# An attention and FFN kernel: FFN weight in two fp16 parts, early units on both row halves, per-head products in two pieces

## The chip, the core and the metric

The kernel runs on one core of a Trainium2 chip. The metric is the device time of one execution in microseconds (us), as the median of several runs; one more execution was profiled.

## What is computed

```python
def _L0_attn_ref(x, w_q, w_k, w_v, w_o):           # x: layer-normalised, B=4, S=2048, D=256
    q, k, v = x @ w_q.T, x @ w_k.T, x @ w_v.T      # 16 heads of 16
    scores = jnp.einsum('bqhd,bkhd->bhqk', q, k) * 16 ** (-0.5)
    out = jnp.einsum('bhqk,bkhd->bqhd', jax.nn.softmax(scores, axis=-1), v)
    return out.reshape(B, S, D) @ w_o.T
def _L0_ffn_ref(x, weight, bias, delta_w, delta_act):
    x_q = mxfp4_pseudo_quant(x, delta_act)         # blocks of 32 rounded to 4-bit values times a scale
    w_q = mxfp4_pseudo_quant(weight, delta_w.reshape(-1, 1))
    return jnp.einsum('bsd,od->bso', x_q, w_q) + bias
xn = _layernorm(x)
return x + _L0_attn_ref(xn, ...) + _L0_ffn_ref(xn, ...)
```

## The kernel before

Five instruction streams are written out by hand, one for each engine, and joined by semaphores; nothing schedules them but the order of the code. TensorE (PE) multiplies, VectorE (DVE) takes row maxima, ScalarE (ACT) takes exponentials and copies PSUM to SBUF, GpSimd (POOL) does elementwise work on SBUF, SyncE (SP) issues every DMA.

**The prologue** runs over 16 chunks n of 512 tokens. For a chunk, PE projects queries and keys (`project`, L812, four banks j of six matmuls of 512 columns; `take_off`, L819) and values (`project_values`, L830), and turns the next chunk (`transpose_x`, L787). ACT and DVE split the results in two fp16 parts, and SP stores them (`store_part`, L389) to DRAM, from where heads load them as operands. ACT's `high(n, j)` waits until the store of chunk n-1 of the same j has landed. Beside that DVE prepares the FFN weight (`weight0` to `weight3`) and the scale of the output weight (`out_amax`, `out_scales`, `low_out`), for which SP stores 128 values of 4 bytes, waits for them to land, and loads them as 128 rows (`spread_amax`, L360 and L362, at n == 2, j == 2). DVE clears four strips of `kop` with a memset of 32 x 2048 (L1252) in chunks 0 to 3.

From chunk 5 on (`FILL_CHUNK`) each chunk also holds four early **units** (`fill`, L834): a unit is two matmuls of 512 columns (`row_product`, L847) whose 1024 columns DVE reduces to a row maximum (`take_fill`, L1197). There are 44 of them. Both matmuls take operands at partitions 64 to 111, loaded by `load_row_operands` at j == 0 of chunk 4 (slot 0); the same data at partitions 0 to 47 comes with `load_score_operands` at j == 2. In `fill`, PE waits for the first (`s_lm`).

**The main loop** runs over 64 heads g, each with 16 steps t. In a step, PE issues scores (t,0), maxima, scores (t,1), maxima, first half of the value product (`values`, L925), scores (t,2), maxima, scores (t,3), maxima, second half. A score matmul (L964, partitions 0 to 49) and a maxima matmul (L847, partitions 64 to 111, for a later head) stand next to each other. ACT takes one exponential for each score bank (L751, four a step), DVE one reduction for each two maxima matmuls (two a step). `maxima` has two pairs of PSUM banks, `ps_m[:, p]`.

Scores share a **ring** of three PSUM banks (`ps_s`, `ring_plan`) with four kinds of small work, each at one place of a head: the turn of the quantised tile (`turn_tile`, after scores (2,1)), the quantised product (`quantised_product`, after (4,1), L943, six matmuls of 256 columns), the turn of the shifts (L861, after (11,1)), and from head 16 on the output product (`out_product`, after (13,1), L952, six matmuls of 256 columns). A ring use waits until ACT has emptied the use three before it. ACT copies each result right behind the exponential of (t,1): `f_qT` (L758), `f_quant` (L762), `shift_rows` (L688), `f_first` (L769). At t = 1 it copies the finished head (`copy_values`, L741). POOL adds `f_quant` and `f_first` to the residual (L593, L596, L623), prepares the shifts (`split_shift`) and quantises the next tile (`quantise`).

At step 4 DVE also takes a small reciprocal (`INVERSE_T`, L1277).

Of the kernel before, what the change touches and what calls it, by code (L numbers as in the profile page):

```python
# [10 lines left out]
I32 = mybir.dt.int32  # L11
# [51 lines left out]
TILE_TURN, QUANT, SHIFT_TURN, OUT = (2, 1), (4, 1), (11, 1), (13, 1)  # L63


def ring_plan():

    uses = []
    for g in range(NG):
        for t in range(KB):  # L70
            for j in range(NJ):
                uses.append((g, "score", t, j))
                for at, what in ((TILE_TURN, "tile"), (QUANT, "quant")):
                    if (t, j) == at:
                        uses.append((g, what, 0, 0))
                if (t, j) == SHIFT_TURN and g < NG - 1:
                    uses.append((g, "shift", 0, 0))
                if (t, j) == OUT and g >= H:
                    uses.append((g, "out", 0, 0))
# [6 lines left out]
def build(nc, x, w_rows, woT, weight, bias, delta_w, delta_act, out):  # L86
# [9 lines left out]
    with ExitStack() as ctx:  # L96
# [38 lines left out]
        w_parts = sb("w_parts", [P, 3, KK, D], BF16)  # L135
# [33 lines left out]
        f_quant = sb("f_quant", [P, D])  # L169
        f_first = sb("f_first", [P, D])  # L170
# [50 lines left out]
        def sum_bank(g, what):  # L221
            return ps_s[:, RING[g, what, 0, 0][0], 0:D]
# [23 lines left out]
        s_wt = sem("w_transposed")  # L246
        s_wp = sem("w_parts_ready")
# [17 lines left out]
        s_lm = [sem(f"row_operands_loaded{s}") for s in range(SLOTS)]  # L265
        s_ms = sem("row_scores_ready")
# [29 lines left out]
        s_xoe = sem("out_product_copied")  # L296
        s_xe = sem("out_tile_ready")
# [22 lines left out]
        def ring_wait(pe, g, what, t, j):  # L320
# [9 lines left out]
            elif kind == "quant":  # L330
                pe.wait_ge(s_qe, user + 1)
            elif kind == "shift":
                pe.wait_ge(s_she, user + 2)
            else:
                pe.wait_ge(s_xoe, user - H + 1)
# [6 lines left out]
        def _(sp):  # L342
# [14 lines left out]
            def spread_amax():  # L357

                sp.wait_ge(s_oa, 1)
                sp.dma_start(o_amax_dram.rearrange("(p a) -> p a", a=1), o_amax[:]).then_inc(s_oas, 16)  # L360
                sp.wait_ge(s_oas, 16)
# [35 lines left out]
            for n in range(NCH):  # L397
# [4 lines left out]
                for j in range(4):  # L402
# [4 lines left out]
                    if n >= CPB and (n - CPB) % 2 == 0 and early < SLOTS:  # L407
                        if early == 0 and j == 0:
                            for part in range(4):
                                sp.wait_ge(s_pst[part], 16 * CPB)  # L410
                            sp.wait_ge(s_ones, SLOTS)
# [34 lines left out]
            def head(g):  # L446
                u, last = g % SLOTS, g >= NG - SLOTS
                if g < NG - 1:
                    follows = tile_of(g + 1)
                    sp.wait_ge(s_fb, 2 * g)  # L450
# [52 lines left out]
        def _(pool):  # L503
# [27 lines left out]
            for n in range(2, NCH):  # L531
                normalise(n)

# [54 lines left out]
            def head(g):  # L588
# [733 lines left out]
```

## Time and profile before

| | us |
|---|---|
| median of 3 runs (2654.88, 2657.39, 2657.46) | 2657.39 |
| profiled execution, its own time | 2655.31 |
| its span in the trace | 2653.3 |
| PE busy | 2600.7 (98%) |
| DVE busy | 2451.9 (92%) |
| ACT busy | 2423.1 (91%) |
| POOL busy | 923.1 (35%) |

The profiled execution is 2.1 us under the median. Busy time is a union of instruction times; neighbours on one engine overlap a little, so an exponential that is shown with 597 ns can follow the one before after less than that. The span has a prologue of about 213 us, 64 heads, and a tail of about 27 us in which the last batch is projected and stored.

### The profile page before, as it was taken

The page shows a single profiled execution, that of the slowest core. Times are in us where ns is not written, and L with a number is a line of the kernel's source. Part 1 is how long each engine was busy: PE and PEld are TensorE (multiplying, and loading weights), DVE is VectorE, ACT ScalarE, POOL GpSimd, SP SyncE. Part 2 cuts the span into 40 slices and gives each one's busy share as a digit, 9 for nine tenths or more (in the row PEclk, how much of TensorE's full clock was granted, in tenths as well). Part 3 has the DMA queues.
Part 4 walks back from the last instruction along what each step waited for, and adds up shares of the span by engine and source line. Part 5 has one row for each costly group of instructions (what it writes and reads, how often), then busy time and mean ns, then how long its engine had stood idle before and what let it go on. Part 6 is the DMA issues. An engine that isn't in the chain of part 4 may idle for free.

```text
span 2653.3 us, 64707 instructions
## 1 busy us (share of the span) xinstructions
PE 2600.7 (98%) x26480; PEld 733.7 (28%) x26480; DVE 2451.9 (92%) x2399; ACT 2423.1 (91%) x4622; POOL 923.1 (35%) x1620
## 2 busy tenths in 40 slices
PE   6999999999999999999999999999999999999998
PEld 4552222222222222222222222222222222222223
DVE  6778999999999999999999999999999999999971
ACT  5558999999999999999999999999999999999995
POOL 2113332333223433443344334432443234324441
PEclk9999999999999999999999999999999999999999
DMA  4641011101111111111111111111111111122111
GB/s 131 176 126 37 24 34 32 34 22 32 33 34 35 37 42 46 37 37 42 46 39 35 42 46 41 33 42 46 42 32 42 50 50 40 50 50 50 41 25 49
DMA packets 127231, 124.98 MB, mean 47 GB/s; under 512 B 42748, under 2 KB 109820, under 8 KB 126456
## 3 DMA queue, kind: packets, MB, share of 16 engines
q1 hardware_dynamic: 126936, 120.86, 17.0%
q8 instruction: 208, 3.41, 0.6%
q14 instruction: 87, 0.71, 0.1%
HBM read 85.66 MB, written 34.46 MB: 45 GB/s over the span
## 4 chain that ended last, share of the span: by engine, by line
PE 93%; ACT 4%; DMA 1%; DVE 1%; issue 0%; POOL 0%; SPq 0%; POOLq 0%; DVEq 0%; ACTq 0%
PE ps_o L925 42%; PE ps_s L964 38%; PE ps_s L812 3%; PE ps_m L847 3%; ACT probs L751 3%; PE ps_s L943 2%; ACT o_raw L741 1%; PE ps_s L952 1%; PE ps_m L830 1%; PE ps_s L935 1%; DMA parts<-split 0%; PE ps_s L819 0%; PE ps_m L1018 0%; PE ps_s L861 0%; PE ps_m L787 0%
## 5 line engine op out<-in xcount | busy, mean ns | idle before, releaser
L1197 DVE TENSOR_REDUCE maxes<-ps_m 128x1 f32<-128x1024 f32 x2048 | 2343.8, 1212 | 103.5 <-PE ps_m L847 100.6
L751 ACT ACTIVATE probs<-ps_s 128x512 f32<-128x512 f32 x4096 | 2215.8, 596 | 96.7 <-PE ps_s L964 65.0
L925 PE MATMUL ps_o<-probs,vall 128*17 128x256 f32 x16384 | 1272.2, 385 | 0.0
L847 PE MATMUL ps_m<-kop,qop 48*128 48x512 f16 x4096 | 1256.2, 382 | 3.9 <-DVE maxes L1197 3.8
L964 PE MATMUL ps_s<-qop,kop 50*128 50x512 f16 x4096 | 1246.8, 382 | 12.7 <-ACT probs L751 9.9
L964 PEld LDWEIGHTS ps_s<-qop,kop 50*128 50x128 f16 x4096 | 253.9, 93 | 905.2 <-ACT probs L751 761.4
L925 PEld LDWEIGHTS ps_o<-probs,vall 128*17 128x17 f32 x16384 | 280.1, 95 | 758.5 <-issue 383.9
L847 PEld LDWEIGHTS ps_m<-kop,qop 48*128 48x128 f16 x4096 | 241.4, 94 | 42.4 <-DVE maxes L1197 33.2
L540 POOL TENSOR_TENSOR row_rise<-maxes 128x16 f32<-128x16 f32 x64 | 13.9, 217 | 650.1 <-DVE maxes L1197 650.1
L596 POOL TENSOR_TENSOR f_sum<-f_sum,f_quant 128x256 f32<-128x256 f32 x48 | 34.8, 725 | 569.0 <-ACT f_quant L762 569.0
L812 PE MATMUL ps_s<-a_tail,w_split 128*128 128x512 f16 x384 | 94.5, 383 | 5.9 <-DVE a_tail L1123 4.5
L670 ACT ACTIVATE split<-ps_s 128x512 f16<-128x512 f32 x64 | 38.2, 597 | 60.8 <-PE ps_s L812 53.4
L596 POOL TENSOR_TENSOR y_tail<-f_sum,f_quant 128x256 f32<-128x256 f32 x16 | 11.6, 725 | 219.9 <-ACT f_quant L762 219.9
L520 POOL TENSOR_SCALAR a_tail<-probs,params 128x256 f32<-128x256 f32 x64 | 34.6, 554 | 143.5 <-DVE params L1110 136.3
L571 POOL TENSOR_SCALAR f_c<-f_c 128x256 f32<-128x256 f32 x64 | 69.6, 1088 | 0.0
L573 POOL TENSOR_SCALAR f_c<-f_c 128x256 f32<-128x256 f32 x64 | 68.3, 1068 | 0.0
L574 POOL TENSOR_SCALAR f_c<-f_c 128x256 f32<-128x256 f32 x64 | 68.3, 1068 | 0.0
L943 PE MATMUL ps_s<-w_parts,f_qT 128*128 128x256 bf16 x384 | 53.0, 274 | 0.0
L812 PEld LDWEIGHTS ps_s<-a_tail,w_split 128*128 128x128 f16 x384 | 34.6, 98 | 52.2 <-issue 13.9
L741 ACT ACTIVATE o_raw<-ps_o 128x512 f32<-128x512 f32 x64 | 38.2, 597 | 11.6 <-PE ps_o L925 11.5
L568 POOL TENSOR_TENSOR f_c<-f_c 128x256 f32<-128x256 f32 x64 | 46.6, 728 | 5.3
L570 POOL TENSOR_TENSOR f_c<-f_c 128x256 f32<-128x256 f32 x64 | 46.7, 729 | 5.0
(146 smaller groups left out, 1182.7 us busy)
## 6 DMA issues: line engine op xcount, KB each, us to landing
qop<-parts SPq DMA_DIRECT2D x384, 64.0 KB, 2.4
kop<-parts SPq DMA_DIRECT2D x384, 64.0 KB, 2.4
parts<-split SPq DMA_DIRECT2D x64, 256.0 KB, 2.2
probs<-x SPq DMA_DIRECT2D x16, 512.0 KB, 4.1
f_x<-x SPq DMA_DIRECT2D x64, 128.0 KB, 2.2
attn<-o_raw SPq DMA_DIRECT2D x252, 32.0 KB, 1.7
a_raw<-attn SPq DMA_DIRECT2D x48, 128.0 KB
a_inv<-inverses SPq DMA_DIRECT2D x96, 64.0 KB
```

The source lines that it names most:

```text
L570: pool.tensor_tensor(f_c4[:], f_c4[:], f_c2[:], ALU.subtract).then_inc(s_fp, 1)
L571: pool.tensor_scalar(f_c2[:], f_c2[:], HALF_STEP, -HALF_STEP, ALU.add, ALU.add).then_inc(s_fp, 1)
L573: pool.tensor_scalar(f_c4[:], f_c4[:], ONE_STEP, -ONE_STEP, ALU.add, ALU.add).then_inc(s_fp, 1)
L574: pool.tensor_scalar(f_c6[:], f_c6[:], TWO_STEP, -TWO_STEP, ALU.add, ALU.add).then_inc(s_fp, 1)
L741: act.activation(o_raw[:], ps_o[:], ACT.Copy).then_inc(s_or, 1)
L751: act.activation(probs[:, (KB * g + t) % PROBS, j], score_bank(g, t, j), ACT.Exp, scale=SCALE).then_inc(s_pr, 1)
L812: mm = pe.matmul(projection_bank(n, j), w_split[:, w, k, j * P:(j + 1) * P], xT[:, n % 2, xp, k], start=(i == 0), stop=(i == len(products) ...
L847: mm = pe.matmul(bank, qop[MAX_ROW:MAX_ROW + KR, s, tile * P:(tile + 1) * P], kop[MAX_ROW:MAX_ROW + KR, s, (2 * p + c) * QC:(2 * p + c + 1 ...
L925: mm = pe.matmul(ps_o[32 * j:32 * j + VE, cols], value_rows(g, t), probs[:, (KB * g + t) % PROBS, j, cols], start=(t == 0 and half == 0), ...
L943: mm = pe.matmul(sum_bank(g, "quant"), f_qT[:, k], w_parts[:, w, k], start=(k == 0 and w == 0), stop=(k == KK - 1 and w == 2))
L964: pe.matmul(score_bank(g, t, j), kop[0:KS, u, t * P:(t + 1) * P], qop[0:KS, u, j * QC:(j + 1) * QC], start=True, stop=True).then_inc(s_sc, 1)
L1197: dve.tensor_reduce(maxes[:, par, tile, p:p + 1], ps_m[:, bank], AX.XY, ALU.max).then_inc(s_mx, 1)
```

## The change

- **FFN weight.** `w_parts` has two fp16 parts in place of three bf16 parts, with a scale for each row (`wp_scale`, made in `weight3`); ACT's copy `f_qT` multiplies the scale in.
- **Quantised and output products.** Each is cut along the contraction (k = 0, 1). `QUANT` is after (4,1) and (7,1), two matmuls each; `OUT` is after (12,1) and (14,1), three matmuls each. Every piece has a ring use, a copy by ACT and an add by POOL of its own, so four copies a head where there were two.
- **Early units.** In `fill`, the first matmul of a unit now takes its operands at partitions 0 to 47, the second at 64 to 111. PE therefore also waits for `s_ld` of the slot, and DVE for both matmuls.
- **Prologue work.** The memsets of `kop` go from DVE to POOL, behind `normalise(2)` to `normalise(5)`. `out_amax` goes from chunk 1 to 4, its store from (2,2) to (5,2), its load from (2,2) to (6,2), `out_scales` and ACT's `wo_split` from chunk 3 to 7, `low_out` from 4 to 8.

```diff
-TILE_TURN, QUANT, SHIFT_TURN, OUT = (2, 1), (4, 1), (11, 1), (13, 1)
+TILE_TURN, SHIFT_TURN = (2, 1), (11, 1)
+QUANT, OUT = ((4, 1), (7, 1)), ((12, 1), (14, 1))
...
-        w_parts = sb("w_parts", [P, 3, KK, D], BF16)
+        w_parts = sb("w_parts", [P, 2, KK, D], F16)
...
                         if j == 0:
+                            sp.wait_ge(s_ones, early + 1)
                             load_row_operands(early, early)
                         if j == 2:
                             load_score_operands(early, early)
-                    if n == 2 and j == 2:
+                    if (n, j) == (FILL_CHUNK, 2):
+                        store_amax()
+                    if (n, j) == (FILL_CHUNK + 1, 2):
                         spread_amax()
...
                 normalise(n)
+                if n < 2 + SLOTS:
+                    pool.wait_ge(s_xn, TC * (n + 1))
+                    pool.memset(kop[32:MAX_ROW, n - 2], SHIFT_UNIT).then_inc(s_ones, 1)
...
-                    pool.wait_ge(s_xoe, f + 1)
-                    pool.tensor_tensor(o_tile[:], f_sum[:], f_first[:], ALU.add).then_inc(s_xe, 1)
+                    pool.wait_ge(s_fb, 3 * (g + 1))
+                    pool.wait_ge(s_xoe, KK * f + 1)
+                    pool.tensor_tensor(f_sum[:], f_sum[:], f_first[:, 0], ALU.add).then_inc(s_xs, 1)
+                    pool.wait_ge(s_xs, f + 1)
+                    pool.wait_ge(s_xoe, KK * (f + 1))
+                    pool.tensor_tensor(o_tile[:], f_sum[:], f_first[:, 1], ALU.add).then_inc(s_xe, 1)
...
-                            act.activation(f_qT[:], tile_bank(g), ACT.Copy).then_inc(s_fqT, 1)
-                        if (t, j) == QUANT:
-                            act.wait_ge(s_xq, g + 1)
-                            act.wait_ge(s_fb, 2 * g)
-                            act.activation(f_quant[:], sum_bank(g, "quant"), ACT.Copy).then_inc(s_qe, 1)
+                            act.activation(f_qT[:], tile_bank(g), ACT.Copy, scale=wp_scale[:, 1:2]).then_inc(s_fqT, 1)
+                        if (t, j) in QUANT:
+                            k = QUANT.index((t, j))
+                            act.wait_ge(s_xq, KK * g + k + 1)
+                            act.wait_ge(s_fb, 3 * g)
+                            act.activation(f_quant[:, k], sum_bank(g, "quant", k), ACT.Copy).then_inc(s_qe, 1)
...
                     pe.wait_ge(s_lm[tau // KB], LOAD)
+                    pe.wait_ge(s_ld[tau // KB], LOAD)
...
-                    row_product(ps_m[:, 0, c], tau // KB, tau % KB, p, c)
+                    row_product(ps_m[:, 0, c], tau // KB, tau % KB, p, c, MAX_ROW * c)
...
-                for k in range(KK):
-                    for w in range(3):
-                        mm = pe.matmul(sum_bank(g, "quant"), f_qT[:, k], w_parts[:, w, k],
-                                       start=(k == 0 and w == 0), stop=(k == KK - 1 and w == 2))
+                for w in range(2):
+                    mm = pe.matmul(sum_bank(g, "quant", k), f_qT[:, k], w_parts[:, w, k], start=(w == 0), stop=(w == 1))
...
-                products = [(k, a, w) for k in range(KK) for a, w in ((0, 0), (0, 1), (1, 0))]
+                products = [(0, 0), (0, 1), (1, 0)]
...
-                if n < SLOTS:
-                    dve.memset(kop[32:MAX_ROW, n], SHIFT_UNIT).then_inc(s_ones, 1)
                 if n == 1:
-                    out_amax()
                     weight0()
                     weight1()
```

On PE, in head 0 of the main loop, this stood around step 4 (`qop,kop` at L964 are scores, L847 maxima, `probs,vall` values, `w_parts,f_qT` the quantised product):

```order
281 L847 MATMUL ps_m<-kop,qop 128x512
282 L943 MATMUL ps_s<-w_parts,f_qT 128x256 x6
283 L925 MATMUL ps_o<-probs,vall 17x256 x4
284 L964 MATMUL ps_s<-qop,kop 128x512
285 L847 MATMUL ps_m<-kop,qop 128x512
```

And this stands there now, at step 4 and again at step 7:

```order
281 L875 MATMUL ps_m<-kop,qop 128x512
282 L972 MATMUL ps_s<-w_parts,f_qT 128x256 x2
283 L955 MATMUL ps_o<-probs,vall 17x256 x4
...
312 L875 MATMUL ps_m<-kop,qop 128x512
313 L972 MATMUL ps_s<-w_parts,f_qT 128x256 x2
314 L955 MATMUL ps_o<-probs,vall 17x256 x4
```

One block of six matmuls between a maxima and a value product became two blocks of two, three steps apart.

On SP, in chunks 2 to 5 of the prologue before (`parts<-split` are the stores of chunks, `probs<-x` loads of x, the `qop` and `kop` rows the loads for the units and heads, first the row operands, then the score operands):

```order
16 L389 DMA parts<-split 128x2x512 x2
17 L360 DMA out_weight_amax<-o_amax 128x1
18 L362 DMA o_amaxes<-out_weight_amax 128x128
19 L389 DMA parts<-split 128x2x512 x2
...
23 L370 DMA qop<-parts 16x2048 x3
24 L370 DMA kop<-parts 16x2048 x3
25 L389 DMA parts<-split 128x2x512 x2
26 L370 DMA qop<-parts 16x2048 x3
27 L370 DMA kop<-parts 16x2048 x3
```

And now:

```order
20 L381 DMA qop<-parts 16x2048 x3
21 L381 DMA kop<-parts 16x2048 x3
22 L400 DMA parts<-split 128x2x512 x2
23 L381 DMA qop<-parts 16x2048 x3
24 L381 DMA kop<-parts 16x2048 x3
25 L400 DMA parts<-split 128x2x512 x2
26 L352 DMA probs<-x 128x4x256
27 L400 DMA parts<-split 128x2x512 x2
28 L368 DMA out_weight_amax<-o_amax 128x1
29 L400 DMA parts<-split 128x2x512 x2
```

The store of 4-byte values moved from ahead of the operand loads to behind them, and its load is no longer the next instruction.

## Rows read from the trace of the kernel before

**Rows 1.** The page: chain that ended last, by engine; groups of instructions.

```profile
PE 93%; ACT 4%; DMA 1%; DVE 1%; issue 0%; POOL 0%; SPq 0%; POOLq 0%; DVEq 0%; ACTq 0%
...
L762 ACT ACTIVATE f_quant<-ps_s 128x256 f32<-128x256 f32 x64 | 24.6, 384 | 0.0
...
L769 ACT ACTIVATE f_first<-ps_s,o_scale 128x256 f32<-128x256 f32 x48 | 22.7, 473 | 0.0
```

**Rows 2.** One line's instructions (L741, once a head), heads 2-16 and 18-58.

```profile
L741 ACT ACTIVATE o_raw<-ps_o x15: 597/597/597, 294.2 to 816.0; 128x512 f32<-128x512 f32 x15
...
L741 ACT ACTIVATE o_raw<-ps_o x41: 597/597/598, 891.6 to 2404.0; 128x512 f32<-128x512 f32 x41
```

**Rows 3.** Timeline of PE, steps 4 and 5: start, length, instruction.

```profile
1237.61 0.39 PE L964 MATMUL ps_s<-qop,kop 50*128 50x512 f16 x1
1237.61 0.39 PE L847 MATMUL ps_m<-kop,qop 48*128 48x512 f16 x1
1237.83 0.38 PE L964 MATMUL ps_s<-qop,kop 50*128 50x512 f16 x1
...
1238.15 0.83 PE L943 MATMUL ps_s<-w_parts,f_qT 128*128 128x256 bf16 x6
1238.90 0.63 PE L925 MATMUL ps_o<-probs,vall 128*17 128x256 f32 x8
...
1240.56 0.39 PE L964 MATMUL ps_s<-qop,kop 50*128 50x512 f16 x1
...
1242.74 0.39 PE L964 MATMUL ps_s<-qop,kop 50*128 50x512 f16 x1
```

**Rows 4.** Timeline of PE, steps 11 and 12.

```profile
1216.12 0.39 PE L964 MATMUL ps_s<-qop,kop 50*128 50x512 f16 x1
...
1218.56 0.39 PE L964 MATMUL ps_s<-qop,kop 50*128 50x512 f16 x1
```

**Rows 5.** Timeline of DVE, steps 4 to 12.

```profile
1203.47 0.24 DVE L1277 RECIPROCAL o_recip<-o_sum 128x16 f32<-128x16 f32 x1
...
1203.63 19.25 DVE L1197 TENSOR_REDUCE maxes<-ps_m 128x1 f32<-128x1024 f32 x17
```

**Rows 6.** Timeline of ACT, steps 1 and 2, where it is behind: four exponentials.

```profile
1232.41 2.06 ACT L751 ACTIVATE probs<-ps_s 128x512 f32<-128x512 f32 x4
```

**Rows 7.** Timeline of PE, chunk 11: an early unit, then the next work.

```profile
160.09 0.60 PE L847 MATMUL ps_m<-kop,qop 48*128 48x512 f16 x2
160.62 1.47 PE L812 MATMUL ps_s<-a_tail,w_split 128*128 128x512 f16 x6
```

**Rows 8.** One line's instructions (L1116, once a chunk), chunks with early units.

```profile
L1116 DVE TENSOR_REDUCE probs<-a_tail x9: 1207/1209/1211, 86.4 to 183.5; 128x32 f32<-128x1024 f32 x9
```

**Rows 9.** Waits of ACT, 40 to 90 us (total, times, longest); DVE in chunks 3, 4.

```profile
ACT split L670 <- DMA parts<-split: 7.3, 2, 4.1
...
61.67 1.21 DVE L1116 TENSOR_REDUCE probs<-a_tail 128x32 f32<-128x1024 f32 x1
...
74.82 1.21 DVE L1116 TENSOR_REDUCE probs<-a_tail 128x32 f32<-128x1024 f32 x1
```

**Rows 10.** DMA issues (count, KB each, us to landing); the four memsets on DVE.

```profile
kop<-parts SPq DMA_DIRECT2D x6, 64.0 KB, 3.4
...
out_weight_amax<-o_amax SPq DMA_DIRECT2D x1, 0.5 KB, 8.9
...
L1252 DVE MEMSET kop<- x4: 1765/1765/1765, 30.0 to 63.4; 32x2048 f16 x4
```

**Rows 11.** Timeline of SP and PE, the score operands and the first unit.

```profile
77.30 2.90 SPq L370 DMA_DIRECT2D kop<-parts  x3
...
77.23 0.60 PE L847 MATMUL ps_m<-kop,qop 48*128 48x512 f16 x2
```

**Rows 12.** Stretches: busy us of PE, PEld, DVE, ACT, POOL; clock, DMA share.

```profile
66.10:69.40 3.30, 3.30 (x14) 1.51 (x12) 3.16 (x7) 3.19 (x8) 0.00 (x0) 0.60 0.56 192
213.00:223.00 10.00, 8.39 (x43) 1.67 (x45) 8.10 (x8) 7.37 (x14) 6.89 (x9) 0.53 0.06 16
```

More of the change, by code:

```diff
@@ L72, in ring_plan @@
                 uses.append((g, "score", t, j))
-                for at, what in ((TILE_TURN, "tile"), (QUANT, "quant")):
-                    if (t, j) == at:
-                        uses.append((g, what, 0, 0))
+                if (t, j) == TILE_TURN:
+                    uses.append((g, "tile", 0, 0))
+                if (t, j) in QUANT:
+                    uses.append((g, "quant", QUANT.index((t, j)), 0))
                 if (t, j) == SHIFT_TURN and g < NG - 1:
                     uses.append((g, "shift", 0, 0))
-                if (t, j) == OUT and g >= H:
-                    uses.append((g, "out", 0, 0))
+                if (t, j) in OUT and g >= H:
+                    uses.append((g, "out", OUT.index((t, j)), 0))
     return {use: (n % BANKS, uses[n - BANKS] if n >= BANKS else None) for n, use in enumerate(uses)}
@@ L219, in value_rows, with sum_bank @@
             return vall[:, g // H * KB + t, g % H]
-        def sum_bank(g, what):
-            return ps_s[:, RING[g, what, 0, 0][0], 0:D]
+        def sum_bank(g, what, k):
+            return ps_s[:, RING[g, what, k, 0][0], 0:D]
         s_const = sem("consts_ready")
@@ L842, in fill, with row_product @@
                 for c in range(2):
[L843 to L848 removed]
+                    row_product(ps_m[:, 0, c], tau // KB, tau % KB, p, c, MAX_ROW * c)
+            def row_product(bank, s, tile, p, c, top):
+                mm = pe.matmul(bank, qop[top:top + KR, s, tile * P:(tile + 1) * P],
+                               kop[top:top + KR, s, (2 * p + c) * QC:(2 * p + c + 1) * QC],
                                start=True, stop=True)
[L850 removed]
+                if top == 0:
+                    mm.then_inc(s_ml, 1)
+                elif c == 1:
                     mm.then_inc(s_ms, 1)
@@ L985, in head @@
                         transpose_shift(g + 1)
-                    if (t, 1) == OUT and g >= H:
-                        out_product(g)
+                    if (t, 1) in OUT and g >= H:
+                        out_product(g, OUT.index((t, 1)))
                     if t == 2 and g:
@@ L1201, in take_fill @@
                 unit = FILL_UNITS * (n - FILL_CHUNK) + i
+                dve.wait_ge(s_ml, unit + 1)
                 take_max(unit, unit // 2 // KB % 2, unit // 2 % KB, unit % 2, 0)
@@ L1259, in _ @@
                 if n == FILL_CHUNK - 2:
-                    out_scales()
                     weight3()
                 if n == FILL_CHUNK - 1:
+                    out_amax()
+                if n == FILL_CHUNK + 2:
+                    out_scales()
+                if n == FILL_CHUNK + 3:
                     low_out()
```

88 lines of the change are left out of this document (54 added, 34 removed).

## The prediction

> **What bounds the kernel now.** I read the chain of waits first: PE holds 93% of the way back from the end [rows 1]. A busy PE is no proof, so I looked at how long a head takes and what its steps are made of. Heads 2 to 16 take (816.0 - 294.2) / 14 = 37.27 us, heads 18 to 58 (2404.0 - 891.6) / 40 = 37.81 us [rows 2]. In the timeline a plain step of PE takes 1242.74 - 1240.56 = 2.18 us, and the step with the quantised product 1240.56 - 1237.61 = 2.95 us, 0.76 more [rows 3]; its six matmuls stand between 1238.15 and 1238.90, 0.75 us, so PE's own work is all of the difference. The output product is of the same shape and number, and I give it the same 0.76. The step that turns the shifts takes 1218.56 - 1216.12 = 2.44 us, 0.25 more than a plain one [rows 4]; there PE has hardly any work, and what is paid is the ring: the scores two places on wait for one exponential more.
>
> DVE is a second bound of nearly the same size. Seventeen reductions in a row take 19.25 us [rows 5]: less the last one's full 1.21 us, 16 follow each other at 1.13 us, 2.26 us a step, 0.08 more than a plain step of PE. With the reciprocal, which adds some 0.17 us [rows 5], DVE needs 16 x 2.26 + 0.17 = 36.33 us a head. So it stands still for 37.81 - 36.33 = 1.48 us a head, and 0.94 us in the early heads. PE can run ahead of DVE only by its two bank pairs. I call L the time by which DVE is behind: a plain step adds 0.08, a long one takes its excess off, below zero DVE idles, above a limit PE waits. With a limit of 0.37 this ledger gives back both head times, 37.27 and 37.81: PE waits for DVE about 0.23 us a head in steps 8 to 10 (0.46 in early heads, 8 to 10 and 14 to 0) and DVE idles at steps 1, 2, 4 and 13. PE's work alone is thus 37.81 - 0.23 = 37.58 us in a late head and 37.27 - 0.46 = 36.81 us in an early one.
>
> **The pieces in a head.** Of six matmuls in 0.75 us, each may cost 0.125 us, or 256 columns at 2.4 GHz (0.107 us, the clock being granted in full) and a fixed 0.11 us at the border to the next kind of work. The second fits better with a unit of the prologue: two matmuls of 512 columns, 0.427 us at that clock, take 160.62 - 160.09 = 0.53 us, a fixed 0.10 [rows 7]. So a quantised piece of two costs 0.21 + 0.11 = 0.33 us, an output piece of three 0.32 + 0.11 = 0.43 to 0.44 us; by the first reading 0.25 and 0.375. Both are above the 0.25 us of the ring wait [rows 4], which then hides beside them. PE's work is 37.58 - 2 x 0.76 + 2 x 0.33 + 2 x 0.44 = 37.60 us in a late head: two matmuls fewer, two borders more, nothing gained by itself. What is gained is the wait for DVE. Ledger of a late head: L 0.07 before step 4, 0.19 us idle there, the reciprocal lifts it to 0.17, then 0.31 at step 6, 0.06 after step 7, 0.27 at step 10, 0.09 after 11, idle 0.28 at 12, 0.30 at 14, 0.28 at 1, 0.22 at 2. L never comes to its limit, so PE never waits, and the head takes 36.33 + 1.26 = 37.59 us, 0.22 less. An early head has no output product: PE's work is 36.81 - 0.76 + 0.66 = 36.71 us, the limit is reached for 0.1 us between steps 15 and 0, and the head takes 36.81 us, 0.46 less. Sum: 43 late heads x 0.22 = 9.5, 15 early ones x 0.46 = 6.9, head 0 another 0.4, and nothing in the last five, where DVE has little left to do: **-16.8 us**. By the matmul price without a border it would be 0.16 x 2 + 0.13 = about 0.3 us a late head more.
>
> The page "TensorE: Matmul & The Clock Gate" of the Trainium skill (section "Wait — 56ns, not 53.3ns?") has warm matmuls start every N / 2.4 GHz + 2.5 ns, 109 ns for 256 columns; six would be 0.66 us, and the row has 0.75 [rows 3]. By the page alone a piece would cost 0.22 or 0.33 us.
>
> What hides: ACT's two extra copies (384 and 473 ns [rows 1]). Where ACT is behind, four exponentials take 2.06 us and so follow each other every (2.06 - 0.60) / 3 = 0.49 us [rows 6]; the four of a plain step are 1.96 us of its 2.18, and a step with a piece is 0.33 to 0.44 us longer, so 1.96 + 0.38 or 0.47 fits. The scale operand makes f_qT longer, by the difference of those two rows 0.09 us; scores (2,2) arrive later than the copy ends, so I take 0 (if not, 64 x 0.09 = 5.8 us). POOL adds 1.45 us a head and is busy for a third of the span; its second add comes at step 7, ahead of the shifts, which wait for maxima until step 9. In the tail the last add ends about 3 us later and POOL's multiplication behind it with it, which the last rows of DMA cover.
>
> **The early units.** The two matmuls of a unit follow each other now, 0.53 us with the border [rows 7]. On different row halves, score and maxima matmuls start together (both at 1237.61) and the next pair 0.22 us later [rows 3]. A unit then costs 0.53 - 0.22 = 0.31 us. A chunk with units takes (183.5 - 86.4) / 8 = 12.14 us [rows 8], which is PE's own work; DVE has a reduction, a low part, the parameters and the amax of 1.21 us [rows 8] behind the third unit; I take it that it still ends before PE asks for the bank again. 44 x 0.22 = **-9.7 us**, and the chunk goes to 11.3 us.
>
> **The stall of chunks 3 and 4.** The store of 4-byte values takes 8.9 us to land [rows 10]; SP waits for it, and the stores of chunk 2 stand around and behind it. ACT waits twice for them, 7.3 us in all, the longer wait 4.1 [rows 9], and PE's clock falls to 1.2 GHz for most of 3.3 us (granted share 0.60) [rows 12]. PE's work without units is 12.14 - 4 x 0.53 = 10.0 us a chunk, 10.2 with small waits; chunk 4 took 74.82 - 61.67 = 13.15 us [rows 9] and chunks 1 to 3 (63.4 - 30.0) / 3 = 11.1 us [rows 10], by memset starts. DVE also loses its 1.77 us memsets there [rows 10]; on POOL, busy 923.1 us of the span, they cost nothing. 3 x 0.9 + 3.0 = **-5.7 us** (bounds -3 and -7).
>
> **The new wait.** PE reaches the first unit at 77.23, and the score operands, which it now needs, are issued until 77.30 + 2.90 = 80.20, and a load lands 3.4 us after its issue begins, of which 0.4 is issue [rows 10, 11]: some 82 to 83 us. They are issued behind the store of (4,2), which ends with chunk 4 in either kernel, so the distance of about 5 us stays, whatever chunks 2 to 4 take. Queued behind it on PE are the transposes of chunk 6 and three projections. If the jam in the issue (2.90 against 1.43 us for three) goes, it is 3 us. I take 4.7, and for a clock that falls after it, 3.3 us at half speed as in [rows 12], 1.7: **+6.4 us** (bounds 3 and 10, the latter with a half clock as long as that at 213 us [rows 12]).
>
> The 4-byte store still jams the queue 8.5 us, now behind the store of (5,2). ACT wants that in chunk 6 some 7 us on, so it waits 2 us where it waited 3.2 (7.3 - 4.1), and PE about 1; SP no longer waits behind it. In chunk 7, ACT's wo_split waits for DVE's out_scales, which stand behind the last reduction: about 1 us in chunk 8. **+2 us** (bounds 0 and 5).
>
> **Sum.** -16.8 - 9.7 - 5.7 + 6.4 + 2 = -23.8 us. Against the profiled execution's 2655.3 that is 2631.5; it lay 2.1 us under the median, so against the median 2633.6. I take **2632.5 us**.
>
> **Rivals.**
> 1. *The prologue gives nothing* (0.17). The wait at the first unit, with 10 us of half clock, and the jam in chunk 6 eat what the units give, or the unit's matmuls don't overlap: -16.8 + 0 gives 2639 to 2641. For: the two waits of [rows 9] came from this very store. Against: they were 7.3 us in all.
> 2. *A piece costs ACT's copy* (0.14). A turn of shifts costs 0.25 us where PE has little to do, the length of ACT's copy there as well. Then pieces cost 0.38 and 0.47 us: a late head 37.74, an early one 36.95: -3 - 5 - 7 = -15, 2641. Against: the six matmuls account for 0.75 of 0.76 us.
> 3. *The ring and the copy add up* (0.04). Each piece holds a bank through exponential, copy and wait, 0.25 + 0.38 or 0.47, so 0.65 us on average. Late heads take 37.58 - 1.52 + 2.6 = 38.66, +0.85 x 43 = +37; early ones about +0.1 each; with the prologue's -7 that is **2686 us, slower**. The kernel is slower than before from 0.48 us a piece on. Against: the ring wait runs beside PE's own work.
> 4. *A border costs nothing* (0.03). Pieces at 0.22 and 0.33 us give late heads 37.16: 20 us below my forecast, 2612. Against: both rows that show a border.
>
> **How the numbers follow.** Forecast 0.62, rivals as given. The range reaches from 2620 (a shorter new wait, pieces at 0.25 and 0.375) to 2645 (rivals 1 and 2): 0.05 or so above, as much below, and the middle holds the rest. A measurement of this kernel can tell about 0.2%, 5.3 us, from no change: slower is rival 3, 0.04; same 0.03, from the far side of rivals 1 and 2; faster 0.93.
>
> **What would show it.** Heads of 36.8 and 37.6 us; steps 4 and 7 of 2.52 us, 12 and 14 of 2.63; no DVE wait of PE at 8 to 10; two matmuls of a unit starting together and chunks of 11.3 us; PE idle for 4 to 5 us at the first unit; ACT waiting for a store in chunk 6 and not in 3 or 4. It is wrong if steps with a piece are longer than 2.7 us, or if chunks stay at 12 us.

## The result and the profile after

| | before | after |
|---|---|---|
| median of 4 runs | 2656.14 (2654.34 to 2657.46) | 2628.40 (2627.33 to 2629.20) |
| profiled execution | 2655.31 | 2629.20 |
| its span | 2653.3 | 2627.4 |

The ratio is 0.9895 (0.9883 to 0.9908): 27.7 us faster by the medians, 26.1 us by the two profiled executions. The forecast was 2632.5 us, so the direction was right and the time 4.1 us lower than forecast, within the range.

The page of the kernel after, busy time and chain of waits:

```profile
PE 2570.1 (98%) x26352; PEld 706.6 (27%) x26352; DVE 2450.7 (93%) x2399; ACT 2458.1 (94%) x4734; POOL 1015.1 (39%) x1736
...
PE 90%; ACT 8%; DVE 1%; issue 1%; DMA 0%; POOL 0%; SPq 0%; POOLq 0%; DVEq 0%; ACTq 0%
```

PE still leads the chain. It is busy for 30.6 us less (2600.7 before). ACT is busy for 35.0 us more (2423.1 before), by its second copies, and the kernel is faster all the same.

**A head.** The copy of the finished head, once a head, for the heads of [rows 2]:

```profile
L765 ACT ACTIVATE o_raw<-ps_o x15: 598/598/599, 284.6 to 800.4; 128x512 f32<-128x512 f32 x15
...
L765 ACT ACTIVATE o_raw<-ps_o x41: 597/598/598, 875.6 to 2378.6; 128x512 f32<-128x512 f32 x41
```

Early heads take (800.4 - 284.6) / 14 = 36.84 us (37.27 before), late ones (2378.6 - 875.6) / 40 = 37.57 us (37.81 before). The timeline of PE in the kernel after (start, length): an output piece in step 12 with the starts of steps 13 and 14, and further on a quantised piece in step 4 and the start of step 5:

```profile
1200.25 0.39 PE L992 MATMUL ps_s<-qop,kop 50*128 50x512 f16 x1
...
1200.79 0.50 PE L980 MATMUL ps_s<-wo_split,a_split 128*128 128x256 f16 x3
1201.22 0.63 PE L955 MATMUL ps_o<-probs,vall 128*17 128x256 f32 x8
...
1202.87 0.39 PE L992 MATMUL ps_s<-qop,kop 50*128 50x512 f16 x1
...
1205.06 0.39 PE L992 MATMUL ps_s<-qop,kop 50*128 50x512 f16 x1
...
1219.41 0.39 PE L992 MATMUL ps_s<-qop,kop 50*128 50x512 f16 x1
...
1219.95 0.39 PE L972 MATMUL ps_s<-w_parts,f_qT 128*128 128x256 f16 x2
1220.27 0.63 PE L955 MATMUL ps_o<-probs,vall 128*17 128x256 f32 x8
...
1221.92 0.39 PE L992 MATMUL ps_s<-qop,kop 50*128 50x512 f16 x1
```

Step 12 takes 1202.87 - 1200.25 = 2.62 us, the plain step 13 behind it 2.19, step 4 1221.92 - 1219.41 = 2.51. The steps before were 2.95 [rows 3]. From the first matmul of a piece to the value product behind it are 0.32 us for two matmuls and 0.43 us for three: as forecast, 0.107 us each and 0.11 once. The page "TensorE: Matmul & The Clock Gate" of the Trainium skill (section "Wait — 56ns, not 53.3ns?") has a warm matmul start every N / 2.4 GHz + 2.5 ns, which makes an estimate of 109 ns for 256 columns, so 0.22 and 0.33 us; the rows measure 0.10 more each, and the rows decide.

What the pieces were to remove is PE's wait for DVE in steps 8 to 10. It can be seen in step 9, before and then after (a score matmul, the maxima matmul that should start with it, and the start of step 10):

```profile
1211.59 0.39 PE L964 MATMUL ps_s<-qop,kop 50*128 50x512 f16 x1
1211.72 0.37 PE L847 MATMUL ps_m<-kop,qop 48*128 48x512 f16 x1
...
1213.89 0.39 PE L964 MATMUL ps_s<-qop,kop 50*128 50x512 f16 x1
```

```profile
1231.00 0.39 PE L992 MATMUL ps_s<-qop,kop 50*128 50x512 f16 x1
1231.01 0.39 PE L875 MATMUL ps_m<-kop,qop 48*128 48x512 f16 x1
...
1233.19 0.39 PE L992 MATMUL ps_s<-qop,kop 50*128 50x512 f16 x1
```

Before, the maxima matmul comes 0.13 us late and step 9 takes 2.30 us; after, 0.01 us and 2.19 us. Over the late heads steps 8 to 10 took 2.26, 2.30 and 2.22 us before, on average DVE's own pace of 2.26 [rows 5], and take 2.19 us each after.

Waits in the stretch of the late heads (875 to 2378 us), of before and then of after:

```profile
DVE maxes L1197 <- PE ps_m L847: 43.9, 120, 0.5
```

```profile
DVE maxes L1236 <- PE ps_m L875: 24.1, 120, 0.2
```

DVE stands still three times a head in both, but for 0.20 us a time instead of 0.37: work that had been bunched behind one step of 2.95 us is spread.

**The prologue.** One row of the table is the time from the first weight load of a chunk's projections to that of the next; the last one ends with the first exponential of the main loop, which comes at 213.7 us before and at 204.3 us after.

| chunk | before | after |
|---|---|---|
| 0 | 11.21 | 12.79 |
| 1 to 4 | 10.31, 11.65, 11.37, 13.72 | 10.31, 9.57, 9.88, 9.54 |
| 5 | 12.24 | 16.71 |
| 6 to 14 | 12.14 each | 11.29 to 11.34 |
| 15 | 16.65 | 16.23 |

The timeline of PE in the kernel after, the first units, then one of chunk 11:

```profile
71.05 0.38 PE L846 MATMUL ps_s<-split,minus_unit 128*128 128x512 f16 x1
75.00 0.39 PE L875 MATMUL ps_m<-kop,qop 48*128 48x512 f16 x2 [3.57 <-DMA kop<-parts]
75.32 1.05 PE L814 MATMUL ps_m<-identf,a_tail 128*128 128x128 f32 x4
76.17 2.77 PE L839 MATMUL ps_s<-a_tail,w_split 128*128 128x512 f16 x6
...
159.56 0.39 PE L875 MATMUL ps_m<-kop,qop 48*128 48x512 f16 x2
159.88 1.47 PE L839 MATMUL ps_s<-a_tail,w_split 128*128 128x512 f16 x6
```

A unit takes 159.88 - 159.56 = 0.32 us, 0.53 before [rows 7]. PE waits 3.57 us for the score operands, and behind that wait six projections take 2.77 us instead of 1.47, since the clock has fallen. Two stretches of the kernel after, the first around that, the second around the start of the main loop, which answers to the second of [rows 12]:

```profile
72.00:84.00 12.00, 9.00 (x45) 4.77 (x46) 5.51 (x13) 4.38 (x9) 0.00 (x0) 0.86 0.40 116
...
205.00:216.00 11.00, 9.74 (x53) 1.73 (x52) 8.13 (x7) 7.21 (x15) 5.78 (x7) 0.53 0.02 6
```

The granted share of 0.86 over 12 us is 3.4 us at 1.2 GHz. Waits of the kernel after from 60 to 110 us, then its issues of SP and its DMA landings around them:

```profile
ACT split L694 <- DMA parts<-split: 2.0, 2, 1.2
```

```profile
71.46 1.35 SPq L381 DMA_DIRECT2D kop<-parts  x3
```

```profile
out_weight_amax<-o_amax SPq DMA_DIRECT2D x1, 0.5 KB, 9.2
```

ACT's 7.3 us of waits [rows 9] have become 2.0, though the store of 4-byte values still takes 9.2 us (8.9 before) in its new place; PE waits for nothing there. The jam in the issue of the score operands is gone, 1.35 us instead of 2.90 [rows 11].

### The profile page after: what moved, and what is told of

It reads as the page before. It is cut to its first block, busy times and chain, and to the rows that moved or that the text cites. A ratio compares the mean times of both kernels' runs of the same rounds, so it can differ in the third digit from the quotient of the medians.

```text
span 2627.4 us, 65063 instructions
## 1 busy us (share of the span) xinstructions
PE 2570.1 (98%) x26352; PEld 706.6 (27%) x26352; DVE 2450.7 (93%) x2399; ACT 2458.1 (94%) x4734; POOL 1015.1 (39%) x1736
## 4 chain that ended last, share of the span: by engine, by line
PE 90%; ACT 8%; DVE 1%; issue 1%; DMA 0%; POOL 0%; SPq 0%; POOLq 0%; DVEq 0%; ACTq 0%
PE ps_o L955 41%; PE ps_s L992 37%; ACT probs L776 6%; PE ps_s L839 3%; PE ps_s L980 2%; PE ps_s L972 2%; ACT o_raw L765 1%; PE ps_m L857 1%; PE ps_m L875 1%; PE ps_s L965 1%; PE ps_m L1046 0%; PE ps_s L846 0%; PE ps_s L891 0%; PE ps_m L814 0%; PE ps_o L814 0%
## 5 line engine op out<-in xcount | busy, mean ns | idle before, releaser
L776 ACT ACTIVATE probs<-ps_s 128x512 f32<-128x512 f32 x4096 | 2218.1, 596 | 44.7 <-PE ps_s L992 16.8
L613 POOL TENSOR_TENSOR f_sum<-f_sum,f_quant 128x256 f32<-128x256 f32 x64 | 46.8, 731 | 757.9 <-ACT f_quant L788 757.9
L875 PEld LDWEIGHTS ps_m<-kop,qop 48*128 48x128 f16 x4096 | 250.8, 94 | 42.6 <-DVE maxes L1236 30.1
L616 POOL TENSOR_TENSOR f_sum<-f_sum,f_quant 128x256 f32<-128x256 f32 x48 | 35.1, 731 | 295.7 <-ACT f_quant L788 295.7
L972 PE MATMUL ps_s<-w_parts,f_qT 128*128 128x256 f16 x256 | 50.2, 278 | 0.0
L788 ACT ACTIVATE f_quant<-ps_s 128x256 f32<-128x256 f32 x128 | 50.2, 392 | 0.0
L585 POOL TENSOR_TENSOR f_c<-f_c 128x256 f32<-128x256 f32 x64 | 46.6, 729 | 5.3
```

The costliest lines, as they stand in the source:

```text
L776: act.activation(probs[:, (KB * g + t) % PROBS, j], score_bank(g, t, j), ACT.Exp, scale=SCALE).then_inc(s_pr, 1)
L875: mm = pe.matmul(bank, qop[top:top + KR, s, tile * P:(tile + 1) * P], kop[top:top + KR, s, (2 * p + c) * QC:(2 * p + c + 1) * QC], start=T ...
L972: mm = pe.matmul(sum_bank(g, "quant", k), f_qT[:, k], w_parts[:, w, k], start=(w == 0), stop=(w == 1))
```

## The experiments

Ten kernels, each timed beside the kernel before. "Against before" is the difference of the medians of the two; for the kernel after it is -27.7 us. Where only a part changes, the trace times of that part say more than the medians, and both are given. The edits are shown in their main lines; the counts of semaphores that go with them are left out, and so are `weight3` and the scale of `f_qT` where the weight has three parts again.

### Both products whole again

Theory: a border costs 0.11 us, a matmul of 256 columns 0.107, and the rest of a head follows from the lag of DVE. The kernel after, with the quantised product whole at step 4 (four matmuls), the output product whole at step 13 (six), and one copy and one add for each.

```diff
-QUANT, OUT = ((4, 1), (7, 1)), ((12, 1), (14, 1))
+QUANT, OUT = ((4, 1),), ((13, 1),)
...
-                for w in range(2):
-                    mm = pe.matmul(sum_bank(g, "quant", k), f_qT[:, k], w_parts[:, w, k], start=(w == 0), stop=(w == 1))
+                for k in range(KK):
+                    for w in range(2):
+                        mm = pe.matmul(sum_bank(g, "quant", 0), f_qT[:, k], w_parts[:, w, k],
+                                       start=(k == 0 and w == 0), stop=(k == KK - 1 and w == 1))
```

> The changed kernel with the products in one piece each again, at steps 4 and 13, but the weight still in two parts (four matmuls, then six). Theory (PE's own work and the ledger of DVE's lag): step 4 takes 2.19 + 0.54 = 2.73 us, step 13 2.95 us; late heads have 37.36 us of PE work and 0.2 us of waits for DVE, so 37.59 us, no more than the 37.58 of the changed kernel; early heads 37.05 us against its 36.84. In all +2 to +3 us, some 2631. Rival (the fine pieces are what frees the late heads): late heads go back to 37.7 to 37.8 us, +5 to +10 us, 2634 to 2639.

Measured: 2631.30 us, ratio 0.9910 (0.9894 to 0.9927), -23.8 against before. Its timeline of PE, the two products:

```profile
1204.76 0.83 PE L976 MATMUL ps_s<-wo_split,a_split 128*128 128x256 f16 x6
1205.51 0.63 PE L949 MATMUL ps_o<-probs,vall 128*17 128x256 f32 x8
```

```profile
1221.62 0.61 PE L967 MATMUL ps_s<-w_parts,f_qT 128*128 128x256 f16 x4
1222.16 0.63 PE L949 MATMUL ps_o<-probs,vall 128*17 128x256 f32 x8
```

Six matmuls take 0.75 us, four 0.54. With 0.43 for three and 0.32 for two, four sizes lie on one line: 0.107 us a matmul and 0.11 once. Early heads take 37.06 us, late ones 37.59, and steps 8 to 10 are 2.26, 2.30 and 2.22 us as before: the wait for DVE is back. So the head times of the forecast's ledger hold, but they have an outcome that the prediction did not spell out: **in late heads the pieces as a whole gain almost nothing** (37.59 to 37.57), and the 0.22 us come from the two matmuls that the FFN weight of two parts saves.

### Only the output product whole

From there the cheapest version can be named: the quantised pieces cure the wait for DVE at steps 8 to 10, while the second output border only costs. The kernel after, with `OUT = ((13, 1),)` alone.

```diff
-QUANT, OUT = ((4, 1), (7, 1)), ((12, 1), (14, 1))
+QUANT, OUT = ((4, 1), (7, 1)), ((13, 1),)
```

> The changed kernel with the output product alone in one piece of six matmuls again, at step 13. Theory: one border less, 0.11 us, and the two quantised pieces keep PE from waiting for DVE: late heads 37.48 us (37.58 now), early heads unchanged at 36.84. 48 heads x 0.1 = -4.7 us, some 2624. Rival (two pieces of output are better than one): late heads 37.6 to 37.8 us, +0 to +10 us.

Measured: 2622.70 us, 0.9875 (0.9860 to 0.9889), -32.4 against before. Its copies of finished heads:

```profile
L762 ACT ACTIVATE o_raw<-ps_o x41: 597/598/598, 875.1 to 2373.8; 128x512 f32<-128x512 f32 x41
```

Late heads take (2373.8 - 875.1) / 40 = 37.47 us, 0.11 less than in the kernel after, exactly one border; steps 8 to 10 are 2.19 us. The main loop takes 2390.6 us against 2395.9. **Cutting the output product was a loss of about 5 us.**

### The first units on one row half

Theory for chunk 5: the wait is for the score operands, not for anything that the units do. The kernel after, with the units of chunk 5 on the upper half (as before the change), and PE's wait for the score operands moved to chunk 6; DVE's count of finished lower matmuls moves with it.

```diff
                     pe.wait_ge(s_lm[tau // KB], LOAD)
+                if n == FILL_CHUNK + 1 and i == 0:
+                    pe.wait_ge(s_ld[0], LOAD)
+                if unit and p == 0 and tau % KB == 0:
                     pe.wait_ge(s_ld[tau // KB], LOAD)
...
-                    row_product(ps_m[:, 0, c], tau // KB, tau % KB, p, c, MAX_ROW * c)
+                    row_product(ps_m[:, 0, c], tau // KB, tau % KB, p, c, MAX_ROW if n == FILL_CHUNK else MAX_ROW * c)
```

> The changed kernel, but the four units of chunk 5 take both matmuls from partitions 64 to 111, as before, so PE waits for the score operands only in chunk 6. Theory: the 3.6 us wait and the half clock after it go, chunk 5 takes 12.1 us in place of 16.7: -4.6 us, some 2624. Rival (the wait only moves, to chunk 6 or to the jam of the 4-byte store): total change under 2 us.

Measured: 2622.68 us, 0.9874 (0.9859 to 0.9889), -32.4 against before. Its timeline of PE at the first unit:

```profile
70.25 0.60 PE L878 MATMUL ps_m<-kop,qop 48*128 48x512 f16 x2 [0.45 <-DMA kop<-parts]
70.79 0.66 PE L814 MATMUL ps_m<-identf,a_tail 128*128 128x128 f32 x4
71.28 1.46 PE L839 MATMUL ps_s<-a_tail,w_split 128*128 128x512 f16 x6
```

The wait is 0.45 us instead of 3.57, and the projections behind it run at full clock. Chunk 5 takes 12.75 us instead of 16.71 (12.1 was expected; 0.45 us of the rest is this wait, for the row operands), and chunks 6 to 14 are as in the kernel after. The first exponential comes at 198.7 us instead of 204.3; 4.0 of that is chunk 5, and 1.6 is chunk 0, which the last section tells of. By the medians it is 4.7 us against the kernel after.

### Both improvements together

The kernel after with the two edits above, output product whole and units of chunk 5 on the upper half:

```diff
-QUANT, OUT = ((4, 1), (7, 1)), ((12, 1), (14, 1))
+QUANT, OUT = ((4, 1), (7, 1)), ((13, 1),)
...
-                    row_product(ps_m[:, 0, c], tau // KB, tau % KB, p, c, MAX_ROW * c)
+                    row_product(ps_m[:, 0, c], tau // KB, tau % KB, p, c, MAX_ROW if n == FILL_CHUNK else MAX_ROW * c)
```

> Output product in one piece and the first four units on one half, together. Theory: the two gains lie in different stages and add up, -4.7 - 4.6 = -9.3 us, some 2619. Rival (a shorter prologue meets another wait): less than the sum, 2622 or more.

Measured: 2617.98 us, 0.9857 (0.9842 to 0.9872), -37.1 against before. Late heads 37.47 us, chunk 5 12.48 us, first exponential at 197.9 us, main loop 2391.0 us. The two gains add up: by "against before" it is 9.4 us under the kernel after, and this version beats both kernels.

### All units on one row half

What are the two row halves worth? The kernel after, with both matmuls of every unit at partitions 64 to 111, and without the wait for the score operands.

```diff
-                    pe.wait_ge(s_ld[tau // KB], LOAD)
...
-                    row_product(ps_m[:, 0, c], tau // KB, tau % KB, p, c, MAX_ROW * c)
+                    row_product(ps_m[:, 0, c], tau // KB, tau % KB, p, c, MAX_ROW)
...
-                dve.wait_ge(s_ml, unit + 1)
```

> The changed kernel with both matmuls of every early unit at partitions 64 to 111 again and no wait for the score operands. Theory (the halves overlap, 0.22 us a unit): chunks 6 to 15 take 12.14 us again (+0.85 x 10), chunk 5 12.1 in place of 16.7 (-4.6): +4 us, some 2632. Rival (chunks were shortened by DVE's lighter load, not by the halves): chunks 6 to 15 stay at 11.3, -4 to -5 us, 2624.

Measured: 2630.25 us, 0.9908 (0.9895 to 0.9922), -24.4 against before. The row of DVE that answers to [rows 8]:

```profile
L1154 DVE TENSOR_REDUCE probs<-a_tail x9: 1207/1209/1210, 92.5 to 189.4; 128x32 f32<-128x1024 f32 x9
```

(189.4 - 92.5) / 8 = 12.11 us a chunk, and by the weight loads 12.14, the value of before. Chunk 5 is 12.43 us. Against it the kernel after gains 8.0 us in chunks 6 to 15 and loses 16.71 - 12.43 = 4.3 us in chunk 5: a net of 3.7 us, and 3.4 by the first exponential (207.7 and 204.3 us).

### Three parts of the weight, in pieces

Pieces without the saved matmuls: the kernel after with three bf16 parts, so that a quantised piece has three matmuls.

```diff
-        w_parts = sb("w_parts", [P, 2, KK, D], F16)
+        w_parts = sb("w_parts", [P, 3, KK, D], BF16)
...
-                for w in range(2):
-                    mm = pe.matmul(sum_bank(g, "quant", k), f_qT[:, k], w_parts[:, w, k], start=(w == 0), stop=(w == 1))
+                for w in range(3):
+                    mm = pe.matmul(sum_bank(g, "quant", k), f_qT[:, k], w_parts[:, w, k], start=(w == 0), stop=(w == 2))
```

> The changed kernel with the FFN weight in three bf16 parts again, so quantised pieces of three matmuls at steps 4 and 7, and no scale operand in the copy f_qT. Theory (256 columns 0.107 us each and a border of 0.11 per piece): steps 4 and 7 take 2.63 us, late heads 37.82 us, which is what the kernel before had, early heads 37.03: 48 x 0.24 + 15 x 0.19 = +14 us, some 2642. Rival (matmuls in a piece are hidden by the ring wait of 0.25 us, so the count does not matter): under +4 us.

Measured: 2640.71 us, 0.9947 (0.9935 to 0.9960), -14.0 against before. Its timeline of PE, a quantised piece:

```profile
1224.18 0.50 PE L972 MATMUL ps_s<-w_parts,f_qT 128*128 128x256 bf16 x3
1224.61 0.63 PE L955 MATMUL ps_o<-probs,vall 128*17 128x256 f32 x8
```

0.43 us, the same as three fp16 matmuls: the type makes no difference, the count does. Late heads take 37.79 us (37.81 before), early ones 37.06. Pieces alone are thus worth nothing late and 0.21 us early. Early, where only the quantised product is cut, they add to the 0.21 us of the saved matmuls (37.27 to 37.06 in the first experiment), which makes the 0.43 us of the whole change.

### The prologue of after, the heads of before

The kernel after with three bf16 parts and both products whole: against the kernel before, only the prologue differs.

```diff
-QUANT, OUT = ((4, 1), (7, 1)), ((12, 1), (14, 1))
+QUANT, OUT = ((4, 1),), ((13, 1),)
...
-        w_parts = sb("w_parts", [P, 2, KK, D], F16)
+        w_parts = sb("w_parts", [P, 3, KK, D], BF16)
```

> The prologue of the changed kernel with the main loop of the one before: three bf16 parts, one piece each at steps 4 and 13. Theory: prologue and loop do not touch each other; head times 37.27 and 37.81 as before and the first exponential at 204 us: 17 us more than the changed kernel, some 2645.5, 10 us less than before. Rival (part of the loop's gain came from the prologue's state, clock or lead): head times between the two kernels'.

Measured: 2646.27 us, 0.9965 (0.9951 to 0.9978), -8.4 against before. Heads take 37.27 and 37.81 us, as in [rows 2], and the first exponential comes at 204.7 us, 9.0 us earlier than before. That excludes rival 1 (the prologue gives nothing).

### A second copy of each quantised piece

Rivals 2 and 3 say that ACT's copies set the price of a piece. The kernel after, with each quantised piece copied twice; the first copy goes to a tile that nobody reads.

```diff
                             act.wait_ge(s_fb, 3 * g)
+                            act.activation(f_twice[:], sum_bank(g, "quant", k), ACT.Copy).then_inc(s_dc, 1)
                             act.activation(f_quant[:, k], sum_bank(g, "quant", k), ACT.Copy).then_inc(s_qe, 1)
```

> The changed kernel in which ACT copies each quantised piece out twice, the first time into a spare buffer: 128 copies of 384 ns more. Theory (the copies lie under PE's own work): a step with a piece holds 4 x 0.49 + 2 x 0.27 = 2.50 us of ACT work against 2.51 us of PE work, so 0 to +6 us. Rival (each copy is paid for in the step): +0.27 to 0.38 us each, +35 to +49 us.

Measured: 2626.50 us, 0.9892 (0.9879 to 0.9906), -28.2 against before, no slower than the kernel after. Its timeline of ACT:

```profile
1218.55 0.39 ACT L790 ACTIVATE f_twice<-ps_s 128x256 f32<-128x256 f32 x1
1218.81 0.40 ACT L791 ACTIVATE f_quant<-ps_s 128x256 f32<-128x256 f32 x1
1219.08 6.47 ACT L778 ACTIVATE probs<-ps_s 128x512 f32<-128x512 f32 x12
```

Each of 128 extra copies takes 1218.81 - 1218.55 = 0.26 us of ACT, 0.52 a head, and late heads stay at 37.57 us, with steps 4 and 7 at 2.51; the main loop takes 2395.6 us (2395.9 in the kernel after). Rivals 2 and 3 fall for the quantised pieces: at these places ACT has room for one more copy. The copies of the output pieces were not doubled; there the rows alone speak, steps 12 and 14 being longer than a plain one by PE's own 0.43 us and no more (2.62 and 2.19).

### Only the 4-byte store and its chain moved

The prologue's gain has two suspects. The kernel before, with `out_amax`, its store and load, `out_scales`, `wo_split` and `low_out` at the places of the kernel after; the memsets stay on DVE.

```diff
-                    if n == 2 and j == 2:
+                    if (n, j) == (FILL_CHUNK, 2):
                         spread_amax()
+                    if (n, j) == (FILL_CHUNK + 1, 2):
+                        load_amax()
```

> The kernel before with one thing changed: the maximum of the output weight, its 4-byte store (to chunk 5, as in the changed kernel), its load (chunk 6), the scales (7) and the low part (8). Theory (the store with the wait behind it made the stalls of chunks 3 and 4): chunks 3 and 4 fall from 11.4 and 13.7 us to 10.3 or less, and the clock does not drop there; -4 to -6 us, some 2651. The store still jams the queue for 8 us, now in chunk 6, at no cost to PE. Rival (DVE's memsets made those chunks long): under -2 us.

Measured over 11 runs: 2651.65 us, 0.9983 (0.9974 to 0.9992), -5.1 against before. From 40 to 110 us ACT waits for no store of a chunk any more (7.3 us before [rows 9]), so that wait did come from the 4-byte store. The stretch that answers to the first of [rows 12], a little wider, and the landing of the store:

```profile
66.00:72.00 6.00, 5.56 (x34) 2.96 (x32) 4.36 (x14) 4.52 (x9) 2.16 (x4) 1.00 1.06 254
```

```profile
out_weight_amax<-o_amax SPq DMA_DIRECT2D x1, 0.5 KB, 9.1
```

The clock stays at 2.4 GHz where it fell to 1.2, chunks 2 to 5 take 11.06, 9.88, 9.65 and 12.67 us, and chunk 6, in which the store now takes 9.1 us to land, is 12.14 like the others. The first exponential comes 5.7 us earlier. Some of that was given back: head 0 takes 40.71 us (39.70), with a half clock of 13.7 us at its start where it was 10.2.

### Only the memsets moved

The kernel before, with the memsets of `kop` on POOL and `s_ones` waited for as in the kernel after.

```diff
+                if n < 2 + SLOTS:
+                    pool.wait_ge(s_xn, TC * (n + 1))
+                    pool.memset(kop[32:MAX_ROW, n - 2], SHIFT_UNIT).then_inc(s_ones, 1)
...
-                if n < SLOTS:
-                    dve.memset(kop[32:MAX_ROW, n], SHIFT_UNIT).then_inc(s_ones, 1)
```

> The kernel before with the four memsets of kop on GpSimd alone, everything else as it was. Theory: chunks 1 and 2 get up to 0.9 us shorter each, the stall of chunk 4 stays: -1 to -2 us, some 2654.5. Rival (the memsets were the cause of the long chunks 1 to 4): -5 to -7 us.

Measured over 11 runs: 2653.85 us, 0.9992 (0.9983 to 1.0001), -2.9 against before; the interval just includes no change, so the sum is not shown, but the chunks are plain. Chunk 2 is 9.56 us (11.65 before), the others 11.58, 11.52 and 13.43, and ACT still waits for the store:

```profile
ACT split L674 <- DMA parts<-split: 6.8, 2, 3.4
```

The stretch in which the clock fell before:

```profile
66.00:70.00 4.00, 4.00 (x26) 2.30 (x24) 3.50 (x12) 3.35 (x8) 0.00 (x0) 1.00 0.51 171
```

Here the expectation missed. Chunk 1 gained nothing and chunk 2 gained 2.1 us, and the stall of chunk 4, which was to stay, shrank by 2.2 us, with the clock granted in full there too, though ACT waited nearly as long as before; chunk 5 is 1.2 us longer (12.24 before). Of these traces only that of the kernel before, where the memsets and the store stood together, has a fallen clock in chunk 4. Taken one at a time, chunks 1 to 4 lose 6.1 us (the store) and 4.1 us (the memsets), together 7.7: the two delays lay partly beside each other.

## Why the prediction was right, and where its sizes were off

- **Where the time went.** The main loop, from the first exponential to the end of the last, fell from 2412.9 to 2395.9 us, -17.0 for a forecast of -16.8. The first exponential came 9.4 us earlier, for a forecast of 7.0. The tail took 0.5 us more.
- **Heads.** 36.84 and 37.57 us for 36.81 and 37.59; steps 4 and 7 2.51 for 2.52, steps 12 and 14 2.62 for 2.63. The reason holds too: in late heads steps 8 to 10 are 2.19 us now, so PE no longer waits there for DVE; in early heads 0.09 us stays at steps 15 and 0, where the prediction kept 0.1. Two parts of the sum missed and nearly cancelled: the last five heads gained 0.8 us where nothing was forecast, and head 0 took 0.2 us more where a gain of 0.4 was. The ledger gave DVE 1.26 us of idle time, at steps 1, 2, 4, 12 and 14; the waits have three a head, at 2, 12 and 14, of 0.2 us each, 0.6 in all. A stop costs DVE some 0.08 us beyond its wait, as reductions in a row overlap by that (1.21 and 1.13 us [rows 5]); the remaining 0.4 us stands in no view shown. So the head time came out, and the places and sizes of the stops only in part.
- **The border** was shown at four sizes, which excludes rival 4. One sum of the prediction is wrong as printed: the gain without a border is 0.16 + 0.13 = 0.3 us a late head, not 0.16 x 2 + 0.13; the result given there is right.
- **"Nothing gained by itself".** The prediction set two saved matmuls against two added borders in late heads and gave all of the gain to DVE's wait. The runs tell it otherwise, with the same total: the saved matmuls alone give the gain while DVE's wait stays, and the pieces pay for the end of that wait with their borders. Saved matmuls alone give 37.59, pieces alone 37.79, both 37.57, saved matmuls with only the quantised product in pieces 37.47. What paid was fewer matmuls and one cut; the second cut was a cost that the forecast held in its sum without naming it as one.
- **Copies hide.** So they do: at the quantised pieces ACT has at least 0.52 us a head to spare. The scale made `f_qT` longer, 511 ns for 431 (0.08 us for 0.09), and cost nothing, as forecast: step 2, in which it stands, takes 3.19 us in the kernel after and in the one with three parts and no scale.
- **Early units.** 0.32 us a unit for 0.31, chunks of 11.29 us for 11.3. Over all of the chunks it came to -8.9 for -9.7: chunk 15 gained only 0.4 of 0.85.
- **The stall of chunks 3 and 4** was mis-sized: chunks 1 to 4 went from 47.05 to 39.30 us, -7.7 for -5.7, beyond the bound of -7. A chunk without units was taken as 10.2 us, and chunks 2 to 4 are 9.5 to 9.9. The forecast gave chunks 1 to 3 0.9 us each and chunk 4 3.0; they gained 0.0, 2.1, 1.5 and 4.2.
- **The new wait** was mis-sized in its first part: 3.57 us for 4.7, since the jam in the issue, which the prediction had as an "if", did go. The half clock was as forecast (3.4 us). In all 16.71 - 11.29 = 5.4 us for 6.4.
- **Chunks 6 and 8** cost nothing where 2 us were forecast (11.29 and 11.33 us). ACT waits 1.2 us in chunk 6 as foreseen (the second part of its 2.0 us), but PE does not wait.
- **Not foreseen**: 1.6 us in chunk 0, which comes and goes with either prologue (last section), and 0.3 us ahead of it.

In sum, for the first exponential: ahead of chunk 0 +0.3, chunk 0 +1.6, chunks 1 to 4 -7.7, chunk 5 +4.5 (the wait 5.4, its units -0.9), chunks 6 to 14 -7.6, chunk 15 -0.4, which with the rounding makes -9.4. Three terms missed to the same side, the stall by 2, the new wait by 1 and chunks 6 and 8 by 2 us. That the prologue still came out within 2.4 us is in part luck: units worth 0.8 us less, and the 1.9 us up to the end of chunk 0, which the change does not make, stood against them.

## What to carry to other kernels

A cut through a block of work costs a fixed border, here 0.11 us, and pays only while it relieves another engine's lag; each cut is to be counted by itself, since a change that holds two hides the loss of one behind the gain of the other. When work is made faster by an operand that it did not need before, its first use decides: the wait there took more than half of what the faster units gave, and four units run in the old way got most of it back. Two delays that lie beside each other (memsets on one engine, a store that another waits for) sum to more when each is taken away alone (6.1 + 4.1 us) than when both are (7.7), so they are to be tried both ways.

## What the runs showed that was not expected

**The clock's first rise.** The timeline of PE at the first projections, before and then after:

```profile
17.27 2.76 PE L812 MATMUL ps_s<-a_tail,w_split 128*128 128x512 f16 x12 [1.41 <-DVE w_split L1157]
```

```profile
17.56 4.36 PE L839 MATMUL ps_s<-a_tail,w_split 128*128 128x512 f16 x12 [1.42 <-DVE w_split L1196]
```

The same twelve matmuls take 2.76 us in one and 4.36 in the other, 1.6 us more. In the latter their weight loads stand 0.43 us apart until 20.5 us, and closer behind that, as they do at 1.2 and 2.4 GHz (six matmuls in 2.77 and 1.47 us above). It is not the change: in the profiled executions of the ten experiments, chunk 0 takes 11.2 us in six and 12.6 to 12.9 in four, 11.2 with the prologue of before and of after, the longer value with that of after and with that of before but for the memsets. What decides between them was not tried.

**The tail.** Twenty-four matmuls of the last projection, with the units of chunk 5 on one row half and then in the kernel after:

```profile
2602.43 5.45 PE L1049 MATMUL ps_m<-wo,a_tail 128*128 128x256 f32 x24 [3.51 <-DMA a_tail<-split]
```

```profile
2608.75 8.50 PE L1046 MATMUL ps_m<-wo,a_tail 128*128 128x256 f32 x24 [3.50 <-DMA a_tail<-split]
```

Behind a wait of the same length they run at full clock in one and mostly at half in the other, 3 us apart, though the code of the tail is the same (the granted share in the latter is 0.51 from 2608 to 2615 us). Together with the first rise that is up to 4.6 us between single executions, as much as some of the edits are worth. It is why the parts above are compared by their own times in the traces.

**A store of 128 values of 4 bytes** took 8.8 to 9.7 us to land in the twelve traces, wherever it stood. Its cost to the kernel is that of its place: with ACT's next wait close behind it 7.3 us of ACT, and with the memsets beside it a fallen clock as well (one trace each); in chunk 6 nothing on PE.

**The longest step of a head** is one that the change leaves alone. Step 2 of the kernel after:

```profile
1214.03 0.38 PE L992 MATMUL ps_s<-qop,kop 50*128 50x512 f16 x1
...
1214.86 0.39 PE L992 MATMUL ps_s<-qop,kop 50*128 50x512 f16 x1 [0.28 <-ACT probs L776]
...
1217.22 0.39 PE L992 MATMUL ps_s<-qop,kop 50*128 50x512 f16 x1
```

It takes 3.19 us in both kernels. With step 1 (1.97 us) that is 0.78 us over two plain steps, three times what the change gains in a late head. ACT copies the finished head at t = 1, and PE waits for an exponential behind it. Whether that copy is the cause was not tried.
